# Two attention layers with expert layers on one core: in the second attention, weighted values of a step in one run, and zero products kept in the last quad only

## The chip, the cores and the metric

The kernel runs on one core of one Trainium2 chip. The metric is the device time of one execution in microseconds (us). The median of three runs of the kernel before is 1555.4 us (1550.94 to 1559.33). Engines are named as the profile names them: PE is TensorE (PEld its weight loads), DVE is VectorE, ACT is ScalarE, POOL is GpSimd, SP is SyncE.

## The reference

Four layers in a row, each followed by an addition of its input and a layernorm, on an input of 2 x 1024 x 256: a polynomial causal attention with 16 heads, a feed-forward layer with two experts, a softmax causal attention with 32 heads of 8 channels, and a feed-forward layer with 32 experts of which 6 are taken. The change lies in the third:

```python
q = split_heads(hidden_states @ Wq.T + bq)          # B=2, H=32, T=1024, dh=8
k = split_heads(hidden_states @ Wk.T + bk)
v = split_heads(hidden_states @ Wv.T + bv)
q, k = apply_rope(q, freqs), apply_rope(k, freqs)
scores = jnp.einsum('bhqd,bhkd->bhqk', q, k) / math.sqrt(dh)
scores = jnp.where(causal[None, None], scores, -jnp.inf)
weights = jax.nn.softmax(scores, axis=-1)
out = jnp.einsum('bhqk,bhkd->bhqd', weights, v)
out = out.transpose(0, 2, 1, 3).reshape(B, T, H * dh)
return out @ Wo.T + bo
```

## The kernel before

The program is written for each engine by a planner: functions named `plan_...` call `do(name, ...)` in one global order, and each engine walks that list and issues what its own function of that name holds. So the order of the calls is the order on every engine's queue, and semaphores (marked with `mark`, waited for by name) do the rest.

The second attention (`plan_second_attention`) goes through 16 **quads** of four heads: quads 0 to 7 are batch 0, quads 8 to 15 batch 1. In this text quad G of the code's loop is "quad G". A quad has two chunks of 512 queries (c = 0 and 1) and in each a list of **key steps** (`key_steps`): 3 for c = 0 and 7 for c = 1, so 10 steps, counted here as 0 to 9. A step is one tile of 128 keys against up to 512 queries; two tiles on the diagonal share a step.

`weights` (the planner's generator) makes one step of a quad, in two halves of two heads each:
- PE `scores` (L2434): key tile times 512 queries for two heads, into one of two pairs of PSUM banks. A head takes 32 rows of the array.
- ACT (L2788): exponential of 128 x 1024 from that pair of banks to `probs`. POOL `mask_weights` (L3710) clears what lies above the diagonal.
- beside the scores, a **unit of maxima**: PE (L2406) multiplies queries and keys of the next quad for two heads, into the other 64 rows of the array and into three single banks, and DVE (L3056 for tiles on the diagonal, L3059 for others) reduces them to row maxima, which `cut_max` and `turn_max` put into the next quad's queries. Quad 0 has its own maxima and those of quad 1 beside it; the last quad has none. Step 5 of a quad has none either.

`weigh` (L2459) multiplies the exponentials of a step with the values of four heads. Each head takes 32 columns of the array, so that four products run side by side; a float32 product stands as two records in the trace. It adds into PSUM bank 7, which is open from the first to the last step of a chunk. It runs two steps late (`WEIGHTS_AHEAD` = 2): the list `due` holds what is still to be weighed. **Before, a step is weighed in two parts** (`weigh_parts`: the first and the second half of its queries, or the two diagonal tiles), and `weigh_due(half)` stands in both halves of `weights`, right behind that half's scores: one part behind each.

`keep_busy` (L2448) is a product of zeros: 128 x 128 times 128 x 512 in bfloat16 into bank 7, which changes nothing in it. Before, there are 54 of them between the projections of the second attention and quad 0 (6 or 12 at a time, between units of maxima and transposes), three ahead of each half of scores in quad 0 (but one), and one ahead of each half in quads 8 to 15, except where bank 7 is closed.

Transposes (L2345) turn queries and keys of a quad ahead of its use (`turn`, between the halves of step 7, 16 of them; `turn_max`, 4; `normalize`, 8). They use the same two pairs of banks as the scores. In batch 0 the projections of batch 1 stand between the steps of quads 5 and 6, and in quads 8 to 14 the output projection, the norm and the routing of the next layer.

## Time and profile before

| what | value |
|---|---|
| median of three runs | 1555.4 us (1550.94 to 1559.33) |
| the profiled execution, its own time | 1562.4 us |
| its span in the profile | 1560.6 us |
| mean granted PE clock | 0.921 |
| busy: PE, DVE, ACT, POOL | 1316.3, 1040.3, 878.7, 679.3 us |
| chain that ended last, by engine | PE 54%, DVE 25%, ACT 11% |
| the second attention, from its first maxima to its last weighted values | about 629 to 1259 us |

The trace gives the start and the length of each instruction, and the releaser of each wait. The granted clock is 1.00 at 2.4 GHz and 0.50 at 1.2 GHz, and a mean between says how much of a stretch was spent at either. Matmuls that run side by side in the array overlap in the trace, so the time from one start to another says more than a duration.

### The profile page before, as it was taken

To read this page: it belongs to the slowest core of one execution; us is meant where nothing else is said; L and a number is where in the kernel's file an instruction comes from. 1 tells how busy PE (TensorE), PEld (TensorE's weight loads), DVE (VectorE), ACT (ScalarE), POOL (GpSimd) and SP (SyncE) were. 2 spreads that over 40 slices of the span, in tenths; PEclk is the share of its full clock that TensorE was granted. 3 is DMA by queue.
4 is the path that set the end of the run, shared out by engine and by line. 5 is a ranking of instruction groups with operands and counts; after the bars stand their busy time and mean duration, and the time that the engine had idled before them with its cause. 6 is when DMAs were issued, how large, how long until landed. Compare 5 with 4: busy or idle time off the path is not lost.

```text
span 1560.6 us, 26673 instructions
## 1 busy us (share of the span) xinstructions
PE 1316.3 (84%) x9514; PEld 832.2 (53%) x9561; DVE 1040.3 (67%) x2747; ACT 878.7 (56%) x1244; POOL 679.3 (44%) x862
## 2 busy tenths in 40 slices
PE   5477757776789999889999898988889979799996
PEld 4233443333567877434444544444444445699985
DVE  6757797768444356768787577777988256455685
ACT  3578627877443343337777566666777641466660
POOL 7477254657201105213232742432237626766661
PEclk9599986988999999879899999989999989899998
DMA  2690000013202101000000000000004444677875
GB/s 93 213 362 25 1 1 1 1 48 104 96 11 71 42 14 42 1 1 1 2 1 1 1 1 1 2 1 1 1 14 163 165 177 153 206 210 209 266 259 222
DMA packets 69080, 124.35 MB, mean 80 GB/s; under 512 B 7318, under 2 KB 55126, under 8 KB 67928
## 3 DMA queue, kind: packets, MB, share of 16 engines
q1 hardware_dynamic: 56664, 85.92, 16.9%
q0 software_dynamic: 12288, 36.72, 6.3%
q8 instruction: 81, 1.33, 0.4%
q14 instruction: 47, 0.39, 0.1%
HBM read 60.22 MB, written 62.39 MB: 79 GB/s over the span
## 4 chain that ended last, share of the span: by engine, by line
PE 54%; DVE 25%; ACT 11%; issue 4%; POOL 3%; DMA 2%; SPq 0%; POOLq 0%; DVEq 0%; ACTq 0%
PE psum L2459 10%; PE psum L2345 8%; PE psum L2434 6%; PE psum L2665 6%; DVE psum L3056 6%; PE psum L2564 5%; DVE probs L3076 4%; PE psum L2688 3%; ACT probs L2790 3%; PE psum L2585 3%; PE psum L2406 3%; PE psum L2448 3%; PE psum L359 2%; DVE neg_max L3059 2%; PE psum L2366 2%
## 5 line engine op out<-in xcount | busy, mean ns | idle before, releaser
L2788 ACT ACTIVATE probs<-psum,exp_shift 128x1024 f32<-128x1024 f32 (+1 forms) x320 | 325.9, 1032 | 154.8 <-PE psum L2434 150.7
L3056 DVE CUSTOM_DVE_ANT_0 psum<-psum,stage 128x512 f32<-128x512 f32 (+3 forms) x512 | 288.6, 617 | 89.7 <-PE psum L2406 89.6
L3710 POOL TENSOR_SCALAR_AFFINE_SELECT probs<-probs 128x512 f32<-128x512 f32 x192 | 139.8, 740 | 375.7 <-ACT probs L2788 271.1
L2434 PE MATMUL psum<-qt,kt 32*128 32x512 f32 (+5 forms) x1152 | 238.1, 448 | 61.3 <-ACT probs L2790 19.7
L2406 PE MATMUL psum<-kt,qt 32*128 32x512 f32 (+3 forms) x768 | 200.2, 441 | 16.7 <-DVE neg_max L3056 10.7
L3076 DVE TENSOR_TENSOR probs<-probs 128x1024 f32<-128x1024 f32 (+1 forms) x136 | 169.1, 1287 | 62.8 <-ACT probs L2790 62.5
L2434 PEld LDWEIGHTS psum<-qt,kt 32*128 32x128 f32 (+1 forms) x1152 | 104.9, 195 | 194.6 <-issue 76.8
L2459 PE MATMUL psum<-probs,v 128*32 128x256 f32 (+3 forms) x2048 | 175.3, 440 | 1.9 <-POOL probs L3710 1.9
L3781 POOL DMA_INDIRECT results<-sp_y,sp_row x128 | 126.0, 984 | 58.7 <-ACT sp_y L2849 30.8
L2790 ACT ACTIVATE probs<-psum 128x1024 f32<-128x1024 f32 (+1 forms) x160 | 140.3, 947 | 5.6 <-PE psum L2434 5.6
L3059 DVE TENSOR_REDUCE neg_max<-psum 128x1 f32<-128x256 f32 (+3 forms) x256 | 110.9, 482 | 33.6 <-PE psum L2406 33.4
L3774 POOL DMA_INDIRECT many_x<-rows,where x96 | 92.9, 968 | 66.0 <-PE psum L2597 21.8
L2406 PEld LDWEIGHTS psum<-kt,qt 32*128 32x128 f32 x768 | 92.1, 190 | 44.4 <-DVE neg_max L3056 26.4
L2345 PE MATMUL psum<-ident,q_rows 128*128 128x128 f32 x384 | 64.3, 308 | 50.5 <-ACT k_rows L2707 26.7
L2459 PE MATMUL psum<-probs,stage 128*32 128x256 f32 (+2 forms) x1280 | 100.6, 401 | 0.0
L2564 PE MATMUL psum<-sp_w,sp_xt 128*128 x512 | 94.6, 327 | 2.2 <-ACT sp_y L2849 1.3
L2564 PEld LDWEIGHTS psum<-sp_w,sp_xt 128*128 128x128 f32 x512 | 86.9, 191 | 6.6 <-issue 3.4
L2345 PEld LDWEIGHTS psum<-ident,q_rows 128*128 128x128 f32 x384 | 46.4, 155 | 73.4 <-DVE q_rows L3033 36.7
L2459 PEld LDWEIGHTS psum<-probs,v 128*32 128x32 f32 x2048 | 48.6, 113 | 64.4 <-issue 48.1
L2707 ACT ACTIVATE qt<-psum 128x512 fp32r<-128x512 f32 (+1 forms) x69 | 52.7, 764 | 43.8 <-PE psum L2345 43.7
L3056 DVE DVE_READ_ACCUMULATOR2_ANT neg_max<- 128x1 f32 x512 | 71.6, 140 | 0.0
L3507 DVE TENSOR_TENSOR shid<-psum,ssilu 128x512 f32<-128x512 f32 x36 | 24.9, 691 | 68.8 <-PE psum L2665 63.5
(361 smaller groups left out, 2615.6 us busy)
## 6 DMA issues: line engine op xcount, KB each, us to landing
many_x<-blank SPq DMA_DIRECT2D x2, 10240.0 KB, 49.9
sp_xs<-many_x SPq DMA_DIRECT2D x64, 320.0 KB, 3.9
sp_w<-in_sparse SPq DMA_DIRECT2D x8, 1280.0 KB, 9.7
x_turned<-results SPq DMA_DIRECT2D x8, 768.0 KB, 7.1
sp_back<-results SPq DMA_DIRECT2D x8, 768.0 KB, 10.6
sorted_x<-blank SPq DMA_DIRECT2D x2, 1152.0 KB, 7.8
sorted_y<-y SPq DMA_DIRECT2D x18, 128.0 KB, 1.7
rows<-in_x SPq DMA_DIRECT2D x4, 512.0 KB, 7.1
```

The source lines that it names most:

```text
L2345: inst = pe.transpose(dst[:, i * P:(i + 1) * P], tile, ident[:])
L2406: scored_max[i] = pe.matmul(psum[:, base:base + (k1 - k0) * P], A.qt[rows, q_slot, tile * P:(tile + 1) * P], A.kt[rows, k_slot, k0 * P:k1 ...
L2434: inst = pe.matmul(psum[:, base - early:base + QCH - q0], A.kt[rows, k_slot, key * P:(key + 1) * P], A.qt[rows, q_slot, c * QCH + q0 - ear ...
L2459: inst = pe.matmul(psum[32 * h:32 * h + 32, bank + q0:bank + q1], A.v_of(b)[:, key, col:col + 32], A.probs[:, slot, h, at:at + q1 - q0], s ...
L2564: inst = pe.matmul(psum[:, at:at + GATED], M.xt[:, x_slot, n * CH + k * P:n * CH + (k + 1) * P], M.w[:, bass.ds(which[2 * p + n], 1), k * ...
L2788: inst = act.activation(dst, view, ACT.Exp, bias=exp_shift[:, 0:1])
L2790: inst = act.activation(dst, view, ACT.Square)
L3056: inst = dve.tensor_tensor_reduce(src, src, causal_bf[:, (4 - cols) * P:4 * P], -1.0, -MASKED, ALU.add, ALU.min, dst)
L3059: inst = dve.tensor_reduce(dst, src, X_AXIS, ALU.max, negate=True)
L3076: dve.tensor_tensor(dst, dst, dst, ALU.mult).then_inc(raised.by(A.layer, b, quad, c, step, h0), 1)
L3710: pool.affine_select(out=dst, in_=dst, compare_op=ALU.is_ge, fill=0.0, base=0, pattern=[[0, 4], [1, P]], channel_multiplier=-1).then_inc(p ...
L3781: pool.indirect_dma_start(results, bass.IndirectOffsetOnAxis(M.row[:, row_slot, n:n + 1], 0), M.y[:, y_slot, n * CH:(n + 1) * CH], None).t ...
```

## The change

In the planner, `due` gets one entry for a step and not two, `weigh_due()` stands once, behind the second half of scores (and its maxima), and a step is weighed whole: four products of up to 512 columns and not two times four of half as many. The delay of two steps stays, and so does the longer delay of a quad's first step. `KEPT_BUSY` holds quad 15 alone, so that quads 0 and 8 to 14 lose their zero products, and those ahead of quad 0 go as well.

```diff
--- before.py
+++ after.py
@@ -44,7 +44,7 @@
 FIRST_ROW = MANY_TILES * P
 PE_ADDS = (8, 10, 12, 14)
 IDLE_PRODUCTS = 48
-KEPT_BUSY = (0, 8, 9, 10, 11, 12, 13, 14, 15)
+KEPT_BUSY = (15,)
 PARTS = ((0, 0, TILES), (1, 0, HALF), (1, HALF, HALF))
 
 MASKED = -1e30
@@ -1146,13 +1146,12 @@
                         do("keep_busy", n=n, opens=out_open[0], free=o_free[0])
 
                 def weigh():
-                    G, c, step, part, slot, ready = due.pop(0)
+                    G, c, step, slot, ready = due.pop(0)
                     b, quad = divmod(G, quads)
-                    bank_free = o_free[0] if step == 0 and part == 0 else ()
-                    done = mark(weighed, L, b, quad, c, step, part)
-                    if part:
-                        probs_ring.give(slot, done)
-                    closes, oc, oc_free = part and step == len(key_steps(c)) - 1, None, ()
+                    bank_free = () if step else o_free[0]
+                    done = mark(weighed, L, b, quad, c, step, None)
+                    probs_ring.give(slot, done)
+                    closes, oc, oc_free = step == len(key_steps(c)) - 1, None, ()
                     out_open[0] = None if closes else False
                     if closes:
                         if c == 0:
@@ -1161,12 +1160,12 @@
                         o_out = mark(act_copied, "o", L, b, quad, c)
                         o_turn[G][2].append(o_out)
                         o_free[0] = (o_out,)
-                    do("weigh", A=A, b=b, quad=quad, c=c, step=step, part=part, slot=slot, waits=(*ready, *bank_free),
-                       first=step == 0 and part == 0, closes=closes, oc=oc, oc_free=oc_free)
-
-                def weigh_due(half):
-
-                    while due and len(due) > 2 * WEIGHTS_AHEAD - 1 - half + 2 * (due[0][1:4] == (0, 0, 0)):
+                    do("weigh", A=A, b=b, quad=quad, c=c, step=step, part=None, slot=slot, waits=(*ready, *bank_free),
+                       first=step == 0, closes=closes, oc=oc, oc_free=oc_free)
+
+                def weigh_due():
+
+                    while due and len(due) > WEIGHTS_AHEAD - 1 + (due[0][1:3] == (0, 0)):
                         weigh()
 
                 def weights(G, c, step, maxima):
@@ -1187,21 +1186,21 @@
                             max_ring.give(q_slot, gone)
                         units = maxima[h0 // 2]
                         if G in KEPT_BUSY:
-                            keep_busy(1 if G else 3)
+                            keep_busy(1)
                         do("scores", A=A, b=b, quad=quad, c=c, step=step, h0=h0, p_slot=p_slot, p_free=p_free, slot=slot,
                            slot_free=slot_free, q_slot=2 + q_slot, k_slot=k_slot, rows_ready=(q_ready[c], *k_ready),
                            qk_done=(), on_act=False, before=start, maxima=max_places(*units[0]) if units else None)
                         for unit in units[1:]:
                             max_unit(unit[0], unit[1:])
-                        weigh_due(h0 // 2)
                         if h0 == 0:
                             yield
+                    weigh_due()
                     if keys[0][0] >= 4 * c:
                         for key, _ in keys:
                             masked = mark(pool_raised, L, b, quad, c, step, "masked", key)
                         do("mask_weights", A=A, b=b, quad=quad, c=c, step=step, p_slot=p_slot, ready=tuple(ready))
                         ready = [masked]
-                    due.extend((G, c, step, part, p_slot, tuple(ready)) for part in range(2))
+                    due.append((G, c, step, p_slot, tuple(ready)))
 
                 def normalize(G, t0=0, t1=TILES):
                     b, quad = divmod(G, quads)
@@ -1266,22 +1265,17 @@
                 project(0, HALF + 3)
                 units = max_units(FIRST_PLANS)
                 for unit in units[0:2]:
-                    keep_busy(6)
                     max_unit(0, unit)
                 cut(0, HALF, TILES, hurry=True)
                 roots[0]()
                 for unit in units[2:4]:
-                    keep_busy(6)
                     max_unit(0, unit)
-                keep_busy(6)
                 turn(0, HALF, TILES)
                 for unit in units[4:6]:
-                    keep_busy(6)
                     max_unit(0, unit)
                 cut_max(0, 0)
                 cut(1)
                 moments[1]()
-                keep_busy(12)
                 turn_max(0, 0)
                 roots[1]()
                 last = BATCH * quads - 1
@@ -2458,7 +2452,7 @@
                         col = (4 * quad + h) * (A.d + 1)
                         inst = pe.matmul(psum[32 * h:32 * h + 32, bank + q0:bank + q1], A.v_of(b)[:, key, col:col + 32],
                                          A.probs[:, slot, h, at:at + q1 - q0], start=first, stop=bool(closes),
-                                         skip_group_check=part is not None)
+                                         skip_group_check=True)
                 inst.then_inc(weighed.by(A.layer, b, quad, c, step, part), 1)
 
             def normalize(A, b, quad, t0, t1, oc, o_ready, pair, pair_free, **_):
```

On DVE, ACT, POOL and SP the order of the instructions is the same before and after; all that moves is on PE. In the rows of the program's order a product counts once, an "x" is the number of instructions in a row, and the line numbers of the changed kernel are six lower (L2428 scores, L2400 maxima, L2453 weighted values, L2339 transposes, L2442 zero products).

**PE, quad 4, steps 5 and 6.** Before:

```order
L2345 MATMUL psum<-ident,q_rows 128x128 x4
L2434 MATMUL psum<-qt,kt 128x512 x2
L2459 MATMUL psum<-probs,v 32x256 x4
L2434 MATMUL psum<-qt,kt 128x512 x2
L2459 MATMUL psum<-probs,v 32x256 x4
L2434 MATMUL psum<-qt,kt 128x512 x2
L2406 MATMUL psum<-kt,qt 128x512 x2
L2459 MATMUL psum<-probs,v 32x256 x4
L2434 MATMUL psum<-qt,kt 128x512 x2
L2406 MATMUL psum<-kt,qt 128x512 x2
L2459 MATMUL psum<-probs,v 32x256 x4
```

The same place in the changed kernel:

```order
L2339 MATMUL psum<-ident,q_rows 128x128 x4
L2428 MATMUL psum<-qt,kt 128x512 x4
L2453 MATMUL psum<-probs,v 32x512 x4
L2428 MATMUL psum<-qt,kt 128x512 x2
L2400 MATMUL psum<-kt,qt 128x512 x2
L2428 MATMUL psum<-qt,kt 128x512 x2
L2400 MATMUL psum<-kt,qt 128x512 x2
L2453 MATMUL psum<-probs,v 32x512 x4
```

The scores of a step's second half now follow its first half (and the maxima beside it), and the weighted values of an earlier step stand behind both in one run.

**PE, quad 14, steps 5 and 6.** Before:

```order
L2434 MATMUL psum<-qt,kt 128x512 x2
L2459 MATMUL psum<-probs,stage 32x256 x4
L2448 MATMUL psum<-stage 128x512
L2434 MATMUL psum<-qt,kt 128x512 x2
L2459 MATMUL psum<-probs,stage 32x256 x4
L2448 MATMUL psum<-stage 128x512
L2434 MATMUL psum<-qt,kt 128x512 x2
L2406 MATMUL psum<-kt,qt 128x512 x2
L2459 MATMUL psum<-probs,stage 32x256 x4
L2448 MATMUL psum<-stage 128x512
```

The changed kernel:

```order
L2428 MATMUL psum<-qt,kt 128x512 x4
L2453 MATMUL psum<-probs,stage 32x512 x4
L2428 MATMUL psum<-qt,kt 128x512 x2
L2400 MATMUL psum<-kt,qt 128x512 x2
L2428 MATMUL psum<-qt,kt 128x512 x2
L2400 MATMUL psum<-kt,qt 128x512 x2
L2453 MATMUL psum<-probs,stage 32x512 x4
```

Here the zero product ahead of each half of scores goes too: 14 in quad 8 and 16 in each of quads 9 to 14, 110 together. Quad 15 keeps 14 of 16.

**PE, between the projections and quad 0.** Before:

```order
L2406 MATMUL psum<-kt,qt 128x384 x2
L2448 MATMUL psum<-stage 128x512 x6
L2345 MATMUL psum<-ident,q_rows 128x128 x4
L2345 MATMUL psum<-ident,k_rows 128x128 x4
L2448 MATMUL psum<-stage 128x512 x6
L2406 MATMUL psum<-kt,qt 128x256 x4
L2448 MATMUL psum<-stage 128x512 x6
L2406 MATMUL psum<-kt,qt 128x256 x4
L2448 MATMUL psum<-stage 128x512 x12
L2345 MATMUL psum<-ident,q_rows 128x128 x4
L2448 MATMUL psum<-stage 128x512 x3
L2434 MATMUL psum<-qt,kt 128x512 x2
```

The changed kernel:

```order
L2400 MATMUL psum<-kt,qt 128x384 x2
L2339 MATMUL psum<-ident,q_rows 128x128 x4
L2339 MATMUL psum<-ident,k_rows 128x128 x4
L2400 MATMUL psum<-kt,qt 128x256 x8
L2339 MATMUL psum<-ident,q_rows 128x128 x4
L2428 MATMUL psum<-qt,kt 128x512 x2
```

All 54 zero products ahead of quad 0 are gone, and the 57 that belong to it (the three in the last rows shown are the first of them). In the whole program 237 zero products become 14.

## Rows read from the trace of the kernel before

**Rows 1.** The page's first part: busy time and share of the span.

```profile
PE 1316.3 (84%) x9514; PEld 832.2 (53%) x9561; DVE 1040.3 (67%) x2747; ACT 878.7 (56%) x1244; POOL 679.3 (44%) x862
```

**Rows 2.** Windows: ahead of quad 0, quads 0, 2, 3, 8-14, 9.

```profile
core 0: us, PE busy (x) PEld busy (x) DVE busy (x) ACT busy (x) POOL busy (x), PEclk, DMA share, GB/s
629.30:647.10 17.80, 17.40 (x88) 8.10 (x89) 14.38 (x55) 4.48 (x11) 1.69 (x5) 1.00 0.01 1
647.10:711.20 64.10, 53.94 (x343) 24.59 (x349) 43.44 (x132) 27.66 (x29) 10.59 (x23) 0.76 0.00 1
741.10:774.40 33.30, 32.77 (x292) 16.03 (x288) 25.25 (x84) 23.74 (x26) 9.16 (x20) 0.85 0.00 1
774.40:804.20 29.80, 28.50 (x292) 14.11 (x288) 24.89 (x84) 23.61 (x26) 9.14 (x19) 1.00 0.01 2
960.40:1210.60 250.20, 224.81 (x2144) 106.92 (x2178) 201.10 (x671) 171.56 (x187) 100.57 (x181) 0.94 0.08 29
1000.10:1040.20 40.10, 36.06 (x300) 15.41 (x304) 27.67 (x95) 24.48 (x26) 16.09 (x34) 0.79 0.00 1
```

**Rows 3.** Windows of line 2448 alone (zero products), quad 0 and quads 8-14.

```profile
647.10:711.20 64.10, 16.09 (x48) 4.69 (x54) 0.76 0.00 1
960.40:1210.60 250.20, 30.57 (x76) 10.62 (x110) 0.94 0.08 29
```

**Rows 4.** The chain by line: ahead of quad 0, quad 0, quads 8-14.

```profile
by line: PE psum L2448 57.2%; PE psum L2406 13.0%; PE psum L2345 7.4%; DVE rows L3532 6.7%; issue 4.2%; DVE psum L2968 4.0%; DVE psum L3056 3.9%; DVE probs L2964 1.9%; DVE probs L2963 1.9%; DVE neg_max L3056 0.4%; DVE qk L2971 0.2%
...
by line: PE psum L2448 19.9%; DVE psum L3056 16.2%; PE psum L2459 14.3%; PE psum L2406 12.1%; PE psum L2434 12.0%; PE psum L2345 11.2%; DVE neg_max L3059 6.6%; issue 2.9%; DVE rows L3133 2.2%; DVE neg_max L3056 1.6%; POOL q_rows L3667 0.4%;
...
by line: PE psum L2459 23.2%; PE psum L2434 17.8%; DVE psum L3056 10.9%; PE psum L2448 7.7%; PE psum L2345 7.0%; ACT probs L2788 5.9%; PE psum L2406 5.5%; issue 4.2%; DVE neg_max L3059 3.1%; ACT qt L2707 2.5%; DVE neg_max L3056 1.5%; PE psu
```

**Rows 5.** Timeline of DVE ahead of quad 0: start, length, line.

```profile
641.52 0.42 DVE L3059 TENSOR_REDUCE neg_max<-psum 128x1 f32<-128x256 f32 x1 [2.37 <-PE psum L2406]
```

**Rows 6.** Timeline of PE, quad 14, steps 5 and 6.

```profile
1199.42 0.39 PE L2448 MATMUL psum<-stage 128*128 128x512 bf16 x1
1199.74 0.50 PE L2434 MATMUL psum<-qt,kt 32*128 32x512 f32 x2
...
1200.17 0.64 PE L2459 MATMUL psum<-probs,stage 128*32 128x256 f32 x8
1200.75 0.39 PE L2448 MATMUL psum<-stage 128*128 128x512 bf16 x1
1201.07 0.50 PE L2434 MATMUL psum<-qt,kt 32*128 32x512 f32 x2
...
1202.44 0.50 PE L2434 MATMUL psum<-qt,kt 32*128 32x512 f32 x2
```

**Rows 7.** Timeline of PE, quad 4, step 5 and the start of step 6.

```profile
819.94 0.50 PE L2434 MATMUL psum<-qt,kt 32*128 32x512 f32 x2
820.37 0.64 PE L2459 MATMUL psum<-probs,v 128*32 128x256 f32 x8
820.94 0.50 PE L2434 MATMUL psum<-qt,kt 32*128 32x512 f32 x2
...
821.94 0.50 PE L2434 MATMUL psum<-qt,kt 32*128 32x512 f32 x2
```

**Rows 8.** Timeline of ACT, quad 4, from step 5 on.

```profile
820.58 4.14 ACT L2788 ACTIVATE probs<-psum,exp_shift 128x1024 f32<-128x1024 f32 x4
```

**Rows 9.** Timeline of DVE, then of PE, quad 4, step 8.

```profile
829.03 0.73 DVE L3056 CUSTOM_DVE_ANT_0 psum<-psum,stage 128x512 f32<-128x512 f32 x1
...
829.67 0.73 DVE L3056 CUSTOM_DVE_ANT_0 psum<-psum,stage 128x512 f32<-128x512 f32 x1
...
830.21 0.38 PE L2434 MATMUL psum<-qt,kt 32*128 32x256 f32 x2
...
831.51 0.38 PE L2434 MATMUL psum<-qt,kt 32*128 32x256 f32 x2
```

**Rows 10.** Timeline of PE, first attention: two steps weighed whole.

```profile
134.98 1.92 PE L2459 MATMUL psum<-probs,v 128*32 128x512 f32 x16
```

## Prediction

> **What bounds the kernel now.** I read the page first: PE is busy for 84% of the span, DVE for 67% [rows 1], so neither is the bound everywhere, and the 630 us of the second attention have to be taken stage by stage. The windows by quad come next [rows 2]. A quad of batch 0 with nothing else in it takes 29.8 us at the full clock (quad 3), in which PE is busy for 28.5, DVE for 24.9 and ACT for 23.6 us. Quad 0 takes 64.1 us at a mean clock of 0.76, quads 8 to 14 take 250.2 us, 35.7 each, at 0.94. Third, the zero products: the trace has 16.1 us of them in quad 0 and 30.6 us in quads 8 to 14 [rows 3], and the chain that ended last goes through them for 57.2% of the 17.8 us ahead of quad 0 (10.2 us), 19.9% of quad 0 (12.8 us) and 7.7% of quads 8 to 14 (19.3 us) [rows 4]. That is 42 us in which the chain stands on work without a result. What it is worth to remove them depends on what is late next, and the timelines show that within a quad.
>
> In step 5, which has no maxima, a half takes 1.00 us from scores to scores on PE in quad 4 (819.94 to 820.94 to 821.94): 0.43 for scores, 0.57 for a part of weighted values [rows 7]. ACT runs its exponentials back to back there, four in 4.14 us and so about 1.0 us each [rows 8]: PE and ACT are level. In quad 14 the same half takes 1.33 us (1199.74 to 1201.07), since the zero product stands 0.32 us ahead of the scores [rows 6]. In steps with four full maxima DVE needs 0.64 us for each (829.03 to 829.67), so 2.6 us a step, and two PE halves of 1.30 us (830.21 to 831.51) are what DVE allows [rows 9]; with the zero product they are 1.37 us (1201.07 to 1202.44) [rows 6].
>
> **The change part by part.** The sum is made against the profiled execution, 1562.4 us, which lies 7 us above the median.
>
> *Zero products of quads 8 to 14, 110 of them, 16 in a full quad.* The two in step 5 are worth 0.33 us each, 0.66. The eight in steps 6 to 9 end on DVE after 0.07 us, 0.5 together. Six stand in other steps; half of them I take as hidden behind DVE, the rest at 0.32: 1.0. So 2.2 us a quad and **-15 us** for seven. Bounds: 0.07 each throughout (-8) and the chain's whole share (-19).
>
> *Zero products ahead of quad 0.* With them gone DVE is late by its own reductions and by two sets of transposes. The largest idle time that DVE has there is 2.37 us ahead of its reduction at 641.52 [rows 5]. I take 1.6 us of it as won, since the transposes that stay will run at the lower clock.
>
> *Zero products of quad 0.* PE is busy for 53.9 us there, 16.1 of them with zeros; the 37.8 us that stay are at a mean clock of 0.76. If all of quad 0 falls to 1.2 GHz they are 37.8 x 0.76 / 0.5 = 57.5 us [rows 2, 3]; with some 2 us of waits the quad takes 59.6, which is 4.5 us less than now. Bounds: no gain, and the clock as now, where DVE's 43.4 us and the waits would allow -11. Both together: **-6 us** for the start.
>
> *The clock in quads 8 to 14.* The products also keep the array active, and PE's clock has fallen where PE had little to do: quad 9 ran at 0.79, quad 2 at 0.85, quad 3 at 1.00 [rows 2]. Quads 2 and 3 have the same rows of work and no zero products, so they price it: 33.3 against 29.8 us, 3.5 us for 0.15 x 33.3 x 2 = 10 us at 1.2 GHz, 0.35 us each. In quads 8 to 14 the clock of 0.94 is 30 us at 1.2 GHz. Without the products some thin stretches will fall that are held now; I take 23 us more of the lower clock, **+8 us**. Bounds: none (0), and every quad like quad 9, whose 0.79 is 16.8 us: 118 in place of 30, +31.
>
> *Weighted values in one run.* A step in two parts costs 2 x 0.57 = 1.14 us of PE [rows 7]; two whole steps took 1.92 us in the first attention [rows 10], 0.96 each. That is 0.18 us on PE for each of 160 steps, 29 us gross. The chain spends 23.2% of quads 8 to 14 on it, 58 us or 51 of 70 steps [rows 4]; with a like share in the other quads 0.18 a step would be -16. Most of it ends on something else: in step 5 ACT's exponentials are as late as PE [rows 7, 8], in steps 6 to 9 DVE [rows 9]. I take -6, mostly from quads with projections among their steps. Against it: a run of 0.96 us now stands between the last maxima of a step and the first of the next. With three single banks DVE has at most 3 x 0.64 = 1.9 us of work ahead; the last product of a step can start when one bank is free, and then come its 0.43, the run's 0.96 and 0.43 of the next: 1.82 and the hand-overs. So DVE idles for up to 0.1 us a step, in five steps of 14 quads, about +3. Together **-3 us**, bounds -16 and +7. The wait for exponentials is no new one: the delay of two steps stays, and no other engine's order changes.
>
> Sum: -15 - 6 + 8 - 3 = **-16 us**, 1546 against the profiled run's 1562.4. The same against the median: **1539 us**.
>
> **The rivals.**
> *The clock takes it back, slower.* Place: quads 8 to 14 and the start. Mechanism: with the zeros gone PE idles while it waits for DVE and the router's steps, falls to 1.2 GHz, and every step then costs about 3.7 us on PE (two scores of 0.86, a run of 1.92) where DVE asks 2.6. For it: quad 9, which falls even with its products [rows 2]. Against it: quads 3 and 4 hold 2.4 GHz without any, and where PE is the bound a shorter quad is a denser one. It decides from (15 + 6 + 3) / 0.35 = 69 us more at 1.2 GHz. With every quad like quad 9 and no gain at the start: -15 + 31 - 3 = +13, **1568 us**. The Trainium skill's rule is on its side (TensorE: Matmul & The Clock Gate, Part 1: The HAM clock gate): the throttled clock is the default, and activity releases it, so that work without a result can pay. Quads 0 and 9 agree that thin stretches fall; that zeros prevent it, no row here shows, since quad 0 has most of them and the lowest clock.
>
> *Nothing is won.* DVE and ACT hold the quads, so that a shorter PE waits. For it: PE, DVE and ACT lie within 5 us of one another in quad 3 [rows 2], and halves with four maxima gain only 0.07. Against: the 0.33 us of a half in step 5, and a chain that stands on PE for most of quads 8 to 14 [rows 4]. Zeros at their lower bound -8, start -2, clock +6: -4, **1551 us**.
>
> **How the numbers follow.** A measurement of this kernel can tell about 0.5%, 7.8 us, from no change. The forecast has 0.57; its own range is 1521 to 1547: from -24 with no loss to the clock, 5 more if the start keeps the clock it has and 5 more toward the bounds of the zeros and the runs, to the -8 that a measurement can tell. The clock rival has 0.21, the second 0.22. The range that holds 8 of 10 reaches to both: **1520 to 1568**. Faster 0.57, no change 0.22, slower 0.21. The point is 1539.
>
> **What would show it.** Right: halves of step 5 in quads 9 to 14 about 1.0 us apart and quads 11 to 14 some 2 us shorter at a like clock; a whole step's eight records of weighted values over 0.96 us; quad 0 near 60 us with a mean clock near 0.5 to 0.6; 50 to 60 us at 1.2 GHz in quads 8 to 14. Wrong: a clock under 0.83 in quads 8 to 14 (85 us or more at 1.2 GHz), quad 0 above 64 us, or idle time of DVE ahead of maxima of 0.3 us or more in each step, which would put the run between scores above what I allow.

## The result and the profile after

The change makes the kernel slower: 1596.5 us (1584.8 to 1609.2, 10 runs) against 1559.3 us (1550.9 to 1567.5, 10 runs), a ratio of 1.0224 with a 95% interval of 1.0188 to 1.0259. The ratio leaves out runs in a slower state, so that it stands for about 35 us, where the two medians lie 37 apart. The forecast was 1539 and its range ended at 1568.

The profiled execution took 1593.1 us, with a span of 1591.3. PE is busy for 1309.7 us of it and DVE for 1044.6, where [rows 1] have 1316.3 and 1040.3.

Windows of the changed kernel (columns as in [rows 2]): quad 0, quads 1 to 7, quad 4 alone, quads 8 to 14, quad 15, quads 1 to 14.

```profile
643.70:702.30 58.60, 48.58 (x236) 23.54 (x236) 43.69 (x134) 27.06 (x29) 11.12 (x26) 0.61 0.00 1
702.30:972.40 270.10, 235.60 (x1743) 115.07 (x1740) 186.28 (x592) 174.64 (x204) 94.53 (x172) 0.90 0.00 1
803.50:834.50 31.00, 26.63 (x228) 12.10 (x224) 25.45 (x84) 23.50 (x26) 9.14 (x19) 1.00 0.01 1
972.40:1246.30 273.90, 237.65 (x1624) 107.47 (x1621) 202.54 (x671) 168.21 (x187) 100.67 (x180) 0.79 0.07 26
1246.30:1290.40 44.10, 37.61 (x265) 17.83 (x267) 11.00 (x35) 29.61 (x34) 24.74 (x31) 0.96 0.40 148
702.30:1246.30 544.00, 473.25 (x3360) 222.55 (x3357) 388.82 (x1262) 342.86 (x391) 195.21 (x352) 0.84 0.04 14
```

The windows of the kernel before that were not needed until now: quads 1 to 7, quad 4, quad 15, quads 1 to 14.

```profile
711.20:960.40 249.20, 233.89 (x2190) 123.10 (x2187) 182.94 (x594) 175.50 (x205) 95.12 (x174) 0.97 0.01 1
804.20:834.10 29.90, 28.59 (x292) 14.11 (x289) 24.97 (x84) 23.62 (x26) 9.19 (x20) 1.00 0.01 1
1210.60:1258.60 48.00, 42.10 (x337) 20.72 (x340) 11.25 (x35) 30.29 (x34) 25.08 (x31) 0.89 0.37 136
711.20:1210.60 499.40, 458.70 (x4332) 230.03 (x4363) 384.05 (x1264) 347.06 (x392) 195.69 (x354) 0.95 0.04 15
```

With [rows 2] this places the 30.7 us between the two spans. (Time at 1.2 GHz is 2 x (1 - clock) x length.)

| stretch | before | after | difference | at 1.2 GHz |
|---|---|---|---|---|
| until quad 1 starts | 711.2 | 702.3 | -8.9 | |
| quads 1 to 7 | 249.2 | 270.1 | +20.9 | 15 to 54 |
| quads 8 to 14 | 250.2 | 273.9 | +23.7 | 30 to 115 |
| quad 15 | 48.0 | 44.1 | -3.9 | 11 to 4 |
| behind it | 302.0 | 300.9 | -1.1 | |

The start gave about what was forecast. Of its 8.9 us, 2.4 lie ahead of anything that differs, as the start of the last bias product of the projections shows (first before, then after); 6.5 lie behind it:

```profile
628.77 0.50 PE L2371 MATMUL psum<-bias_rows,ones 2*128 2x512 f32 x1
626.40 0.50 PE L2365 MATMUL psum<-bias_rows,ones 2*128 2x512 f32 x1
```

The loss lies in quads 1 to 14, and its first half in quads that have zero products in neither kernel: only the run of weighted values differs there. Quad 4, at the full clock in both, is 1.1 us longer although PE is busy for 2 us less. The timeline of PE in its step 9 and at the start of the next quad, changed kernel (L2428 scores, L2400 maxima, L2453 weighted values; in brackets the idle time before, and what ended it), answers to [rows 9]:

```profile
831.77 0.38 PE L2428 MATMUL psum<-qt,kt 32*128 32x256 f32 x2
831.78 0.50 PE L2400 MATMUL psum<-kt,qt 32*128 32x512 f32 x2
...
832.29 0.50 PE L2400 MATMUL psum<-kt,qt 32*128 32x512 f32 x1
833.13 0.49 PE L2400 MATMUL psum<-kt,qt 32*128 32x512 f32 x1 [0.33 <-DVE neg_max L3050]
833.55 1.06 PE L2453 MATMUL psum<-probs,v 128*32 128x512 f32 x8
834.54 0.50 PE L2428 MATMUL psum<-qt,kt 32*128 32x512 f32 x2
```

Four maxima are issued with only scores between them. The first three find the three single banks; the fourth, at 833.13, stands for 0.33 us until DVE gives one back. Only then comes the run, and the next scores behind it. The step takes 2.77 us (831.77 to 834.54) where two halves took 2.60 before ([rows 9], 1.30 for one). The waits of PE in quads 3 and 4 of the changed kernel (us in total, times, longest), then the one for the same thing in the kernel before:

```profile
PE psum L2400 <- DVE neg_max L3050: 3.9, 10, 0.7
PE psum L2400 <- DVE neg_max L3053: 1.2, 2, 0.6
```

```profile
PE psum L2406 <- DVE neg_max L3056: 0.5, 2, 0.2
```

PE stands 5.1 us ahead of a maximum in two quads; before it was 0.5. The Trainium skill names such a sign (Perfetto Trace Analysis, Optimization Strategy): a gap that repeats on the engine that should be full can mean too few buffers in PSUM. The trace agrees, with twelve such waits in 62 us.

### The profile page after: what moved, and what is told of

Its sections match the earlier page's. It is cut to its first block, busy times and chain, and to the rows that moved or that the text cites. A ratio compares the mean times of both kernels' runs of the same rounds, so it can differ in the third digit from the quotient of the medians.

```text
span 1591.3 us, 24223 instructions
## 1 busy us (share of the span) xinstructions
PE 1309.7 (82%) x8311; PEld 816.1 (51%) x8314; DVE 1044.6 (66%) x2747; ACT 873.2 (55%) x1244; POOL 680.6 (43%) x862
## 4 chain that ended last, share of the span: by engine, by line
PE 52%; DVE 25%; ACT 13%; issue 4%; POOL 3%; DMA 2%; SPq 0%; POOLq 0%; DVEq 0%; ACTq 0%
PE psum L2453 11%; PE psum L2339 8%; DVE psum L3050 6%; PE psum L2659 6%; PE psum L2428 5%; PE psum L2558 5%; PE psum L2400 4%; ACT probs L2782 4%; DVE probs L3070 4%; ACT probs L2784 3%; PE psum L2682 3%; PE psum L2579 3%; PE psum L359 2%; PE psum L2360 2%; DVE neg_max L3053 2%
## 5 line engine op out<-in xcount | busy, mean ns | idle before, releaser
L2782 ACT ACTIVATE probs<-psum,exp_shift 128x1024 f32<-128x1024 f32 (+1 forms) x320 | 316.4, 1027 | 187.0 <-PE psum L2428 185.6
L2428 PE MATMUL psum<-qt,kt 32*128 32x512 f32 (+5 forms) x1152 | 242.1, 460 | 59.6 <-ACT probs L2784 19.3
L2400 PE MATMUL psum<-kt,qt 32*128 32x512 f32 (+3 forms) x768 | 224.4, 485 | 52.5 <-DVE neg_max L3050 36.3
L2428 PEld LDWEIGHTS psum<-qt,kt 32*128 32x128 f32 (+1 forms) x1152 | 111.5, 208 | 235.7 <-issue 73.3
L2453 PE MATMUL psum<-probs,v 128*32 128x512 f32 (+3 forms) x1536 | 171.8, 560 | 1.9 <-POOL probs L3704 1.9
L2400 PEld LDWEIGHTS psum<-kt,qt 32*128 32x128 f32 x768 | 98.9, 217 | 110.2 <-DVE neg_max L3050 82.1
L2339 PE MATMUL psum<-ident,q_rows 128*128 128x128 f32 x384 | 69.6, 326 | 51.6 <-ACT k_rows L2701 25.7
L2453 PE MATMUL psum<-probs,stage 128*32 128x512 f32 (+3 forms) x768 | 98.5, 621 | 0.0
L2339 PEld LDWEIGHTS psum<-ident,q_rows 128*128 128x128 f32 x384 | 50.2, 165 | 81.8 <-DVE q_rows L3027 35.8
L2360 PE MATMUL psum<-wqkv_hi,xt 128*128 128x512 f32 x128 | 55.3, 443 | 17.8 <-DVE probs L2985 14.1
```

Of the source, the lines that this page charges most:

```text
L2339: inst = pe.transpose(dst[:, i * P:(i + 1) * P], tile, ident[:])
L2400: scored_max[i] = pe.matmul(psum[:, base:base + (k1 - k0) * P], A.qt[rows, q_slot, tile * P:(tile + 1) * P], A.kt[rows, k_slot, k0 * P:k1 ...
L2428: inst = pe.matmul(psum[:, base - early:base + QCH - q0], A.kt[rows, k_slot, key * P:(key + 1) * P], A.qt[rows, q_slot, c * QCH + q0 - ear ...
L2453: inst = pe.matmul(psum[32 * h:32 * h + 32, bank + q0:bank + q1], A.v_of(b)[:, key, col:col + 32], A.probs[:, slot, h, at:at + q1 - q0], s ...
L2782: inst = act.activation(dst, view, ACT.Exp, bias=exp_shift[:, 0:1])
```

## The experiments

All twelve were compared with the kernel before on the same chip. Ratios have 95% intervals; sizes come from one profiled execution each. The four kernels with short or fewer maxima leave out a part of the work; they show what waits for what, and are no versions to use.

| kernel | us | ratio |
|---|---|---|
| run, zero products as before (e1) | 1590.6 | 1.0212 [1.0170, 1.0254] |
| two parts, zero products out (e2) | 1549.6 | 0.9954 [0.9924, 0.9983] |
| two parts, out at the start alone (e3) | 1555.8 | 0.9976 [0.9950, 1.0001] |
| two parts, out in quads 8 to 14 alone (e4) | 1563.7 | 1.0022 [0.9991, 1.0054] |
| two parts in one place (e5) | 1592.7 | 1.0230 [1.0182, 1.0278] |
| run behind the first half (e6) | 1607.3 | 1.0315 [1.0269, 1.0361] |
| run, short maxima (f1) | 1501.4 | 0.9632 [0.9582, 0.9681] |
| two parts, short maxima (f2) | 1484.7 | 0.9491 [0.9448, 0.9534] |
| changed kernel, waits filled (f3) | 1578.9 | 1.0111 [1.0063, 1.0158] |
| two parts, in one place where no maxima are (f4) | 1555.1 | 0.9959 [0.9927, 0.9991] |
| run, two maxima a step (g1) | 1470.3 | 0.9438 [0.9401, 0.9474] |
| two parts, two maxima a step (g2) | 1482.8 | 0.9510 [0.9475, 0.9546] |

### The two halves of the change apart (e1 to e4)

e1 takes the run and keeps the zero products; against the changed kernel:

```diff
-KEPT_BUSY = (15,)
+KEPT_BUSY = (0, 8, 9, 10, 11, 12, 13, 14, 15)
...
-                            keep_busy(1)
+                            keep_busy(1 if G else 3)
...
                 for unit in units[0:2]:
+                    keep_busy(6)
                     max_unit(0, unit)
...
```

> The weighted values in one run behind the second half, all zero products kept as before. What the two traces show: quads 1 to 7, which hold no zero products in either kernel, went from 249.2 to 270.1 us, so only the run can be the cause there. Theory A (the run is the whole cause, the zero products of quads 8 to 14 cost time as forecast): quads 1 to 7 at 270, quads 8 to 14 at 274 to 289 us (250.2 before), the kernel at 1605 to 1620 us. Theory B (the run costs what it costs in quads 1 to 7, the zero products hold the clock in quads 8 to 14): quads 1 to 7 at 270, quads 8 to 14 at 250 to 258 us, the kernel at 1580 to 1590 us. If quads 1 to 7 stay at 250 us, both fall, and the way in which quad 0 is left decides (theory C).

e2 is the kernel before without zero products but quad 15's; the calls ahead of quad 0 are gone too:

```diff
-KEPT_BUSY = (0, 8, 9, 10, 11, 12, 13, 14, 15)
+KEPT_BUSY = (15,)
...
                 for unit in units[0:2]:
-                    keep_busy(6)
                     max_unit(0, unit)
...
```

> The weighted values in two parts as before, all zero products out but those of quad 15. Theory A (the run is the whole cause): start 9 us shorter, quads 1 to 7 at 249, quads 8 to 14 at 235 to 250 us, the kernel at 1535 to 1553 us. Theory B (the zero products hold the clock in quads 8 to 14): start 9 us shorter, quads 1 to 7 at 249, quads 8 to 14 at 265 to 274 us with 80 us or more at 1.2 GHz, the kernel at 1565 to 1578 us. Theory C (a quad 0 without zero products leaves the clock lower behind it): quads 1 to 7 at 260 to 270 us here already.

e3 is e2 with `KEPT_BUSY = (8, 9, 10, 11, 12, 13, 14, 15)`, e4 the kernel before with `KEPT_BUSY = (0, 15)` and nothing else changed.

> The weighted values in two parts as before, zero products out ahead of quad 0 and in quad 0 alone. Theories A and B alike: quad 1 starts 9 us earlier, the rest as before, the kernel at 1550 to 1554 us by the profile. Theory C (a quad 0 without zero products leaves the clock lower behind it): quads 1 to 7 at 260 to 270 us in place of 249, the kernel at 1562 to 1575 us.

> The weighted values in two parts as before, zero products out in quads 8 to 14 alone. From the run with all of them out (quads 8 to 14 at 246.5 us with 72 us at 1.2 GHz against 250.2 with 31) what they cost and what they hold of the clock are nearly even: quads 8 to 14 at 243 to 252 us, the kernel at 1550 to 1562 us. By the forecast's own terms (15 won, 8 given back): 1553 to 1556 us. If the zero products were worth more than they cost: 1565 us or more.

Windows of e1: quads 1 to 7, 8 to 14, 1 to 14.

```profile
713.30:975.40 262.10, 226.95 (x1740) 112.86 (x1737) 186.16 (x593) 174.67 (x204) 94.83 (x174) 0.93 0.00 1
975.40:1245.40 270.00, 236.87 (x1689) 105.81 (x1716) 201.23 (x670) 168.64 (x187) 101.23 (x181) 0.89 0.07 27
713.30:1245.40 532.10, 463.82 (x3429) 218.66 (x3453) 387.39 (x1262) 343.31 (x391) 196.05 (x355) 0.91 0.04 14
```

Windows of e2: quads 1 to 7, quad 1 alone, quads 8 to 14, quads 1 to 14.

```profile
704.40:955.70 251.30, 237.76 (x2188) 124.98 (x2184) 182.98 (x592) 175.64 (x204) 94.72 (x174) 0.95 0.01 1
704.40:734.30 29.90, 28.61 (x292) 14.08 (x288) 25.01 (x85) 23.61 (x26) 10.03 (x27) 1.00 0.01 1
955.70:1202.20 246.50, 230.93 (x2074) 112.33 (x2071) 200.41 (x673) 168.83 (x187) 100.62 (x180) 0.85 0.08 29
704.40:1202.20 497.80, 468.69 (x4258) 237.31 (x4255) 383.38 (x1264) 344.48 (x391) 195.35 (x353) 0.90 0.04 15
```

Windows of e3, quads 8 to 14 and 1 to 14, then of e4, quads 8 to 14:

```profile
707.50:1200.20 492.70, 454.01 (x4332) 229.82 (x4363) 384.30 (x1264) 346.80 (x391) 195.12 (x354) 0.96 0.04 15
955.30:1200.20 244.90, 220.75 (x2144) 106.77 (x2178) 201.17 (x671) 171.37 (x187) 100.23 (x181) 0.96 0.08 30
```

```profile
959.50:1209.60 250.10, 234.56 (x2072) 113.93 (x2069) 200.37 (x673) 169.36 (x187) 100.20 (x180) 0.84 0.08 29
```

The run alone costs 33 us, nearly the whole loss. Neither case of e1's expectation came out: the kernel's time is nearest to theory B's, but quads 8 to 14 are 20 us longer with their zero products in place, which B excludes and which is less than A wants; and quads 1 to 7 are 13 us longer, not 21. Quads 1 to 7 hold the same instructions in e1 and in the changed kernel, so the 8 us between their 262.1 and 270.1 are not explained by either theory. Without zero products and in two parts the kernel is 7 us faster, as theory A said. Theory C falls: behind a quad 0 without zero products, quads 1 to 7 take 251.3 us (e2) and 247.8 (e3: 707.5 to 955.3), as before.

In quads 8 to 14 the zero products are nearly an even trade. e2 and e4 lack them, at clocks of 0.85 and 0.84, which is 74 and 80 us at 1.2 GHz, and take 246.5 and 250.1 us; the kernel before and e3 have them, at 0.94 and 0.96, 30 and 20 us, and take 250.2 and 244.9. About 50 us more at 1.2 GHz, priced at 0.35 as forecast, is 17 us, against the 15 that the forecast gave the products; no run measures these two apart. Quads 8 to 14 are the same instructions in the kernel before and e3, and in e2 and e4, so that some 4 to 5 us between two executions are scatter. e4's time lies 2 us above what was expected, and its interval does not tell it from no change.

### Place or width (e5, e6)

e5 keeps two parts of half the width, but issues both behind the second half; e6 puts e1's whole run behind the first half.

```diff
-                        weigh_due(h0 // 2)
                         if h0 == 0:
                             yield
+                    weigh_due(1)
```

```diff
                         if h0 == 0:
+                            weigh_due()
                             yield
-                    weigh_due()
```

> The two parts of a step's weighted values issued one behind the other behind the second half (the products keep their widths), zero products as before. If the place of the run is the cause (TensorE stands before the banks of the maxima and of the scores, and the run comes after): quads 1 to 7 at 262 to 270 us and full-clock quads 3 and 4 at about 31.0 in place of 29.85 us, the kernel at 1578 to 1590 us or above. If the width of the products is the cause (fewer and wider products): quads 1 to 7 at 249 to 253 us, the kernel within 5 us of before.

> The weighted values in one run behind the FIRST half's scores and maxima, zero products as before. Theory (four maxima in a row upon three banks): the other gap between units is now without weighted values, so it is as in the run behind the second half: full-clock quads at 31 to 31.3 us, the kernel at 1583 to 1600 us. Rival (the run behind the second half costs because it delays the next step's scores): full-clock quads at 29.9 us or less, the kernel at 1550 to 1570 us.

A quad at the full clock of e5 (quad 1), then of e6 (quad 2):

```profile
710.70:741.80 31.10, 26.65 (x292) 14.19 (x288) 25.59 (x85) 23.49 (x26) 10.43 (x28) 1.00 0.00 1
```

```profile
744.90:775.90 31.00, 26.41 (x230) 12.49 (x224) 25.31 (x85) 23.30 (x26) 9.11 (x19) 1.00 0.01 2
```

Both have the 31 us and the lower PE time of the run. e5 issues the same 292 matmuls a quad as the kernel before, and saves the same 2 us of PE as the whole width (26.65 against 28.6): neither the saving nor the loss comes from the width, both from the place. Which half the run stands behind does not matter to a full-clock quad. e6's time lies above its expectation; its profiled execution, at 1586 us, is the lowest of its runs, so that this trace does not show what the others lose.

### What the run makes PE wait for (f1, f2, g1, g2)

Two pairs take work out of the maxima, the changed kernel and e2 each. In the first, DVE reduces 128 columns of a maximum; in the second the maxima of heads 2 and 3 are not made, a constant stands for them, and the exponentials take a quarter of their argument (not among the lines shown).

```diff
+                        if A.softmax:
+                            at, cols = at + cols - 1, 1
                         src = bank[:, at * P:(at + cols) * P]
```

```diff
-                        units = maxima[h0 // 2]
+                        units = [unit for unit in maxima[h0 // 2] if unit[2] == 0]
...
+                if A.softmax and (b, g, plan, h0) == (0, 0, FIRST_PLANS[0], 0):
+                    dve.memset(A.neg_max[:, :, :, :, 2:4], -10.0)
```

> The changed kernel with VectorE's maxima of the second attention taken over 128 columns in place of up to 512 (so the maximum of a row leaves out most of its keys; nothing else is changed), to be set beside the next run, which is the same with the weighted values in two parts. A reduction of 512 columns takes 0.68 to 0.73 us, one of 128 columns 0.30 to 0.33 us, so VectorE's share of a quad falls from 25 to about 13 us and a bank for maxima is free long before TensorE wants it. Theory of the bank (the run costs because TensorE stands before a bank of the maxima and VectorE then before the run): with the banks free the run's own saving is left, 1.9 us of TensorE per quad: full-clock quads at 26 to 27.5 us against 28 to 29.5 in the next run, and the kernel 10 to 30 us below the next run. Rival (the run costs by itself, in the clock or before the pairs of banks for scores): the kernel still 25 to 45 us above the next run.

> The kernel with the weighted values in two parts and the zero products out but those of quad 15, with VectorE's maxima over 128 columns as in the run before this one. TensorE is busy for 28.6 of the 29.9 us of a full-clock quad there, so little is to be won: full-clock quads at 28 to 29.5 us by either theory, the kernel at 1525 to 1545 us.

> The changed kernel with the second attention's maxima of heads 2 and 3 of every quad left out (a constant stands for them, and the exponentials take a quarter of their argument so that they stay in range): one unit, two maxima, per step in place of two units, riding on the second half's scores, so never more than two maxima come in a row upon the three single banks. VectorE's work per quad is then as in the pair with short maxima, about 13 us. To be set beside the next run, the same in two parts. Theory (four maxima in a row upon three banks make TensorE stand): no wait of TensorE before a maximum is left, and the run's saving shows: full-clock quads 0.5 to 2 us shorter than in the next run, the kernel 5 to 30 us below it. Rival (the run delays the scores and with them the exponentials, whatever the banks of the maxima): full-clock quads 0.5 us or more longer than in the next run, the kernel 8 us or more above it.

> The same leaving out of the maxima of heads 2 and 3 with the weighted values in two parts and the zero products out but those of quad 15. By either theory no wait before a maximum; full-clock quads at 24 to 27 us, the kernel at 1440 to 1490 us.

Windows of a full-clock quad and of quads 1 to 14: f1, f2, g1, g2, one fence each.

```profile
748.30:776.40 28.10, 25.10 (x228) 11.66 (x225) 14.32 (x84) 23.19 (x26) 9.13 (x20) 1.00 0.01 1
692.00:1153.80 461.80, 407.67 (x3363) 196.41 (x3359) 225.22 (x1261) 339.02 (x391) 192.30 (x350) 0.95 0.04 15
```

```profile
746.20:772.80 26.60, 25.08 (x294) 12.39 (x290) 13.75 (x85) 22.98 (x27) 9.09 (x20) 1.00 0.01 2
692.90:1126.80 433.90, 398.86 (x4257) 204.34 (x4253) 221.05 (x1264) 336.26 (x392) 193.54 (x352) 0.97 0.05 17
```

```profile
678.10:704.60 26.50, 22.59 (x207) 10.02 (x204) 13.64 (x45) 23.05 (x26) 10.04 (x28) 1.00 0.01 1
678.10:1118.50 440.40, 378.18 (x3024) 179.47 (x3021) 219.35 (x702) 336.57 (x391) 192.89 (x350) 0.93 0.04 16
1118.50:1166.30 47.80, 40.82 (x265) 18.32 (x267) 11.53 (x35) 29.57 (x34) 27.65 (x34) 0.89 0.39 143
```

```profile
686.00:712.10 26.10, 23.85 (x270) 11.19 (x266) 13.90 (x45) 22.97 (x27) 9.93 (x28) 1.00 0.00 1
686.00:1118.10 432.10, 392.11 (x3920) 192.57 (x3917) 221.94 (x705) 336.05 (x392) 196.73 (x356) 0.94 0.05 18
1118.10:1181.90 63.80, 59.00 (x337) 27.10 (x341) 10.77 (x33) 30.55 (x34) 23.74 (x30) 0.59 0.27 100
```

Quads 1 to 14 are compared, since the totals hold other stretches too: quad 15 of g2 ran at 0.59 and is 16 us longer than g1's (the third rows), and g1 reaches quad 1 at 678.1 us where g2 does at 686.0.

| maxima | run | two parts | run costs | full-clock quad |
|---|---|---|---|---|
| all, whole (changed kernel, e2) | 544.0 | 497.8 | 46.2 | 31.0 and 29.9 |
| all, short (f1, f2) | 461.8 | 433.9 | 27.9 | 28.1 and 26.6 |
| two a step, whole (g1, g2) | 440.4 | 432.1 | 8.3 | 26.5 and 26.1 |

The first expectation missed. With DVE's work halved the run still costs 1.5 us in a quad at the full clock: making DVE faster does not remove the wait. The second missed at the quad (0.4 us longer, not 0.5 to 2 shorter), although g1's total is 12 us below g2's. But with two maxima in a row in place of four, and about the same DVE time per quad as f1, the cost falls to 8 us. Waits of PE in f1 (quads 1 and 2), then for banks of scores in g1 and in g2 (quad 1):

```profile
PE psum L2400 <- DVE neg_max L3052: 1.6, 5, 0.5
PE psum L2400 <- DVE neg_max L3055: 0.7, 2, 0.3
```

```profile
PE psum L2430 <- ACT probs L2784: 1.3, 4, 0.5
```

```profile
PE psum L2431 <- ACT probs L2785: 0.6, 2, 0.3
```

f1 still stands 2.3 us in two quads ahead of a maximum, which f2 never does. g1 has no such wait; what is left to it is the two pairs of banks for scores, which the exponentials give back: 1.3 us a quad against 0.6. So it is the row of four maxima upon three banks, and a smaller rest is scores upon two pairs. How much of the fall to 8 us comes from PE's own work, which is less in g1 and g2 too (22.6 us a quad against 25.1 in f1), these runs do not separate.

### The clock, and where a run is free (f3, f4)

f3 puts one zero product a step into the wait, ahead of the second half's maxima, in quads 1 to 14 of the changed kernel; these maxima then stand behind the scores and no longer among them. f4 puts e2's two parts in one place in steps without maxima.

```diff
+                        fill = 0 < G < BATCH * quads - 1 and h0 and units
...
+                        if fill:
+                            keep_busy(1)
-                        for unit in units[1:]:
+                        for unit in units if fill else units[1:]:
```

```diff
-                        weigh_due(h0 // 2)
+                        if h0 or maxima[0] or maxima[1]:
+                            weigh_due(h0 // 2)
```

> The changed kernel with one zero product per step in quads 1 to 14 between the second half's scores and the unit of maxima behind them, where TensorE stands 0.3 to 0.7 us before a bank in full-clock steps. If the stall takes the time through the clock (TensorE that stands is slowed): the stretch at 1.2 GHz in quads 1 to 14 falls from 170 us to 90 or less, and the kernel to 1570 to 1585 us. If the stall takes the time itself: the clock may rise, but quads at full clock stay at 31 to 32 us and the kernel at 1590 to 1605 us.

> The kernel with two parts and the zero products out but those of quad 15, with the two parts back to back behind the second half only in steps that have no unit of maxima beside them: one step of ten in quads 1 to 14, all of quad 15. Theory of the bank: where no maxima are fed the run costs nothing and saves 0.19 us a step, so 2 to 3 us over quads 1 to 14 and 3 to 4 us in quad 15 (47.5 to 44), the kernel at 1542 to 1546 us against 1549.6. Rival (the run costs by itself): 1550 to 1555 us.

Windows of f3, quad 3 and quads 1 to 14; then of f4, quad 3 and quad 15.

```profile
768.80:800.50 31.70, 29.85 (x235) 13.32 (x231) 25.44 (x84) 23.57 (x26) 9.12 (x19) 1.00 0.00 1
702.20:1229.60 527.40, 483.29 (x3458) 225.37 (x3454) 386.97 (x1262) 343.72 (x391) 194.82 (x352) 0.93 0.04 14
```

```profile
765.70:795.80 30.10, 28.49 (x295) 14.20 (x291) 24.95 (x84) 23.74 (x26) 9.13 (x20) 1.00 0.01 1
1208.10:1251.80 43.70, 37.82 (x340) 19.99 (x339) 11.69 (x35) 29.62 (x34) 25.44 (x31) 0.97 0.42 149
```

Work without a result in the wait makes the changed kernel 18 us faster: the clock of quads 1 to 14 goes from 0.84 to 0.93, from 174 to 74 us at 1.2 GHz, while a quad at the full clock gets 0.7 us longer. So much of the loss goes through the clock. At 0.35 the 100 us would be 35, less 10 for the products; 16.6 are seen in these quads, and the difference of 8 stays open. The Trainium skill tells of a like case (TensorE: Matmul & The Clock Gate, A second HAM failure mode: psum-queue depth-cycling): a kernel in which PE, cycling through PSUM banks, idled so often between groups of matmuls that its clock went back and forth between the two levels. The trace agrees: with the run the clock falls in quads 1 to 7 too, from 0.97 to 0.90.

f4 won nothing: 0.9959 against e2's 0.9954, level with what its rival ("the run costs by itself") allowed. Quad 15 comes to 43.7 us as expected (e1 and the changed kernel have 43.7 and 44.1 there, e2 47.5 at a clock of 0.90), but a quad at the full clock takes 30.1, not 29.7. The trace shows why: step 5, the one without maxima, got longer, 2.23 us (781.37 to 783.60) where it was 2.00 [rows 7]. PE has two scores in a row there and waits for the second pair of banks, which ACT still copies transposed queries from:

```profile
781.37 0.50 PE L2430 MATMUL psum<-qt,kt 32*128 32x512 f32 x2
782.17 0.50 PE L2430 MATMUL psum<-qt,kt 32*128 32x512 f32 x2 [0.30 <-ACT qt L2703]
783.60 0.50 PE L2430 MATMUL psum<-qt,kt 32*128 32x512 f32 x2
```

So a step without maxima is not free either: the scores have a short ring of their own. That the run is free without maxima holds for quad 15 alone.

Of the kernels that leave out no maxima, the one that beats both is e2, by half a per cent over the kernel before (f4 is level with it).

## Why the prediction was wrong

**Weighted values in one run, -3: the step that failed.** The forecast had -6 of saving and +3 of waits; e1 measured +33 for the run alone. The wait's mechanism stood in the text and the trace shows it, but its size was wrong. Once a step DVE gives a bank back, PE makes the last maximum in it, then the run, then the next scores and maxima, and only those give DVE work again. The text put this at 0.43, 0.96 and 0.43, 1.82 us "and the hand-overs", against 1.9 of work for DVE, and took up to 0.1 us a step. From step 8 to 9 of quad 4, changed kernel, DVE and then PE:

```profile
830.15 0.14 DVE L3050 DVE_READ_ACCUMULATOR2_ANT neg_max<- 128x1 f32 x1
...
832.32 0.70 DVE L3050 CUSTOM_DVE_ANT_0 psum<-psum,stage 128x512 f32<-128x512 f32 x1
```

```profile
830.35 0.50 PE L2400 MATMUL psum<-kt,qt 32*128 32x512 f32 x1
830.78 1.07 PE L2453 MATMUL psum<-probs,v 128*32 128x512 f32 x8
```

From 830.15, where DVE has finished with a bank and reads the maximum out, to its next maximum at 832.32 it is 2.17 us: 0.20 until the last maximum starts, 0.43 until the run, 0.99 for the run (the next scores start at 831.77, above), 0.55 until DVE has something to reduce. DVE has three reductions left, 0.65 us apart, which cover 1.95, and 0.22 are lost, twice the most that was allowed. Steps 8 and 9 come out 0.2 us longer (the latter 2.77 against 2.60), and a quad 1.1 to 1.2, which over 14 quads is 15 to 17 us, above the bound of +7. The text's sign of being wrong, 0.3 us of DVE in each step, was set too high to catch it.

The saving did not come. PE's busy time fell by 2 us in a quad at the full clock, and all of it turned into waits; only quad 15, which has no maxima, is shorter with the run (43.7 us in e1, 48.0 before), and a part of that is its clock, 0.96 against 0.89. And the term had no clock in it: with the run alone, the clock of quads 1 to 14 falls from 0.95 to 0.91, 50 to 96 us at 1.2 GHz, 16 us at 0.35. Waits and clock make 31 to 33, and e1's quads 1 to 14 show 32.7 (532.1 against 499.4).

The lower bound of this term was also added up wrong, though nothing hangs on it: a like share of all 160 steps, 51 of 70, is 117 steps of 0.18 us, -21 and not -16.

**The clock in quads 8 to 14, +8: sized too small, and too few quads.** In two parts the lower clock grows there by some 50 us, not 23, which is 17. With the run it grows in all of quads 1 to 14: from 50 us before to 96 with the run alone, to 100 with the zero products alone out (0.90 in e2), to 174 with both (0.84). 124 us at 0.35 is 43. So the sum for quads 1 to 14 is +16 of waits, +43 of clock and -15 of zero products: +44, and 44.6 were measured. That this comes so near is partly luck, since the same price missed f3 by 8 us. That both together add 124 us where each alone adds 46 and 50 is read from one profiled execution each, and no run here explains it. By the ratios the whole change costs 9 us more than its two halves added up (1.0224 against 1.0212 and 0.9954), about as much as the intervals leave open.

The text read the clock of single quads as a sign of their work ("quad 2 at 0.85"). The same 33.3 us at 0.85 stand in quad 3 of e2 and in quad 4 of e3, with the same instructions and with quad 2 at the full clock: so the quad's own work does not decide which one falls.

**Zero products of quads 8 to 14, -15: it fits, but was not measured by itself.** With a clock term of 17 it gives the near zero that e4 measured.

**The start, -6: right in size, not in its parts.** From the last bias product to quad 1 the changed kernel is 6.5 us shorter. Quad 0 takes 58.6 us where 59.6 were taken, but at a clock of 0.61 and not 0.5, and with PE busy for 48.6 us and idle for 10, where 57.5 and 2 were taken. The two errors cancel, which is luck.

**The rivals.** "The clock takes it back" named a part of it: the sign it gave, a clock under 0.83 in quads 8 to 14, is there (0.79). Its time of 1568 held quads 1 to 7 at no loss and the run at -3, and fell short by both. "Nothing is won" is nearest to what the zero products alone did (e2 and e4).

## What to carry to other kernels

Work that stands between two users of a short ring of buffers is also the time in which the ring comes back; before it is gathered in one place, count how many buffers are then wanted in a row. A saving of busy time on the engine that waits is worth nothing there, and its new gaps can cost a second time, through the clock. Work without a result pays in a wait that is there anyway (18 us in f3), and hardly where it stands ahead of work that is due (e4).

## What was not expected of the hardware

PE's busy time was no measure of how full PE is. In e2 a full-clock quad has PE busy for 28.6 of 29.9 us, so 28 to 29.5 were expected of f2. With DVE's reductions short, the same matmuls are busy for 25.1 of 26.6 us, and the kernel takes 0.9491 of the time before, against 0.9954. The matmuls of maxima run beside those of scores when a bank is free in time, and by themselves when it is not; the wait is then in the busy time. Two maxima of one half, in the kernel before and in f2:

```profile
831.52 0.79 PE L2406 MATMUL psum<-kt,qt 32*128 32x512 f32 x2
770.80 0.50 PE L2401 MATMUL psum<-kt,qt 32*128 32x512 f32 x2
```

So the banks of the maxima held even the kernel before, where the waits show 0.5 us in two quads.
